# All projections of the causal attention made in its head; two groups' kept where later tables are loaded; last two periods in another order

## Chip, cores and metric

The kernel runs on all 8 cores of one Trainium2 chip, each core computing half of the 512 tokens' outputs of one of 4 sequences. The metric is device time in microseconds (us) of the slowest core. Engines: TensorE (PE; PEld is its weight load), VectorE (DVE), ScalarE (ACT), GpSimd (POOL), SyncE (SP), which issues the DMAs.

## What is computed

Two transformer layers with modulation. Layer 0 is causal attention (16 heads of 8 features, T = 512) and a gated mixture of experts, layer 1 is attention with relative positions and a second mixture. The change lies in the attention of layer 0:

```
h = _layernorm(x, axis=-1) * (1 + ca) + sa
q = (h @ Wq).reshape(b, t, 16, 8) * scale
k = (h @ Wk).reshape(b, t, 16, 8) * scale
v = (h @ Wv).reshape(b, t, 16, 8)
dot = jnp.einsum('bqhd,bkhd->bhqk', q, k)
attn = jax.nn.softmax(jnp.where(causal, dot, -jnp.inf), axis=-1)
x = x + ga * (jnp.einsum('bhqk,bkhd->bqhd', attn, v).reshape(b, t, 128) @ Wo)
```

## The kernel before

`add_causal_attention` works on four groups of four heads. A group's queries and keys are one 128x512 product each (`project_queries`, `project_keys`) into a bank of PSUM. ScalarE rounds the result into `q_hi` or `k_hi` (`round_queries`, `round_keys`), VectorE makes from that and the unrounded result the stacked operand `qst` or `kst` (`stack_queries`, `stack_keys`), and GpSimd spreads the stacked keys over four padded tensors, one a head (`pad_keys`, L766), between steps of its own background work: it splits weights of later stages into two parts (`prepare_weights`, a CAST at L1902 and a TENSOR_TENSOR at L1911 for each piece), fed by SP's `load_raw`.

TensorE then makes scores twice. `scores(g, s)`, eight steps a group, gives VectorE the row maxima (`maximum`, L698). `turn_maxima(g)` transposes them, `add_maxima` adds them to the queries, and `key_scores(g, u)`, twelve steps a group, makes transposed scores with the maxima taken off, which ScalarE puts through the exponential (`exp`, L638). `values(g, j)` multiplies with the values, ScalarE copies the result out (`copy_out`), `sums` turns it, VectorE divides (`normalise`).

Each engine has its own list of instructions and keeps to the order in which they are written; semaphores join them. Of TensorE there is a part ahead (`before`: the first two groups' projections, then eight `scores(0, s)`, each followed by three idle products of `keep_clock`), here called the fill, and then periods p = 0 to 4 (`body`). Period p starts with `turn_maxima(p)` and holds `scores(p+1, ..)`, `key_scores(p, ..)`, `values(p-1, ..)` and, for p = 0 and 1, the projections of group p + 2. Period 4 has only the rest of group 3. Three things make group p + 1 wait: its padded keys (`k_padded`, which `scores(p+1, 0)` needs), its maxima, and the two banks 4 and 5 that `key_scores` shares with ScalarE in turn (`exp_bank`). After period 4 all engines meet at a barrier, and the layer norm `ln0f` follows.

`const_own` and `wqk1` are tables of layer 1; SP loads them during the fill.

Of the kernel before, what the change touches and what calls it, by code (L numbers as in the profile page):

```python
# [405 lines left out]
def add_causal_attention(nc, ps, xT, xP, hT, vall, wqk, wv, output, gate, k, keys, selection, raw_split, start, background):  # L406
# [9 lines left out]
    with ExitStack() as ctx:  # L416
# [5 lines left out]
        key_bank = lambda g: ps[:, (6, 5, 7, 7)[g], :]  # L422
# [28 lines left out]
        exp_bank = lambda u: ps[:, 4 + u % 2, :]  # L451
# [23 lines left out]
        def _(pe):  # L475
            def project_queries(g):
                if g >= 2:
                    pe.wait_ge(qmax_ready, g - 1)
                    pe.wait_ge(k_stacked, g)
                    pe.wait_ge(start["modulation"].ready, 1)  # L480
                pe.matmul(query_bank(g), wqk[:, 0, g, :], hT[:], start=True, stop=True).then_inc(query_done, 1)

            def project_keys(g):
                if g >= 2:
                    pe.wait_ge(q_stacked, g + 1)
                pe.matmul(key_bank(g), wqk[:, 1, g, :], hT[:], start=True, stop=True).then_inc(key_done, 1)

            def project_values():
                pe.wait_ge(k_stacked, 1)
# [26 lines left out]
            def turn_maxima(g):  # L516
                pe.wait_ge(max_ready, NS * (g + 1))
                pe.wait_ge(k_stacked, min(g + 2, NG))
                if g == NG - 1:
                    pe.wait_ge(output.gated_ready, 1)  # L520
# [4 lines left out]
            def key_scores(g, u):  # L525
# [5 lines left out]
                wait_past(pe, exp_ready, g * NST + u - 1)  # L531
# [35 lines left out]
            def idle_products(p, count):  # L567
                if p == NG:
                    keep_clock(pe, k, ps[:, 0, :], count)

            def before():
# [11 lines left out]
            def body(p):  # L583
                now, ahead, more, tail = p < NG, p + 1 < NG, p + 2 < NG, p > 0
# [10 lines left out]
                for u in range(NST):  # L595
# [4 lines left out]
                    if tail:  # L600
# [3 lines left out]
                        elif u == 4:  # L604
                            if p == NG:
                                turn_x()
                            sums(p - 1)
                            idle_products(p, 6)
# [12 lines left out]
        def _(act):  # L621
            def round_queries(g):
                act.wait_ge(query_done, g + 1)
                wait_past(act, q_stacked, g)
                act.copy(q_hi[:], query_bank(g)).then_inc(q_rounded, 1)

            def round_keys(g):
                act.wait_ge(key_done, g + 1)
                wait_past(act, k_stacked, g)
                act.activation(k_hi[:], key_bank(g), ACT.Identity, bias=k["one_row"], scale=1.0).then_inc(k_rounded, 1)  # L630
# [25 lines left out]
            def body(p):  # L656
                now, more, tail = p < NG, p + 2 < NG, p > 0
                if p == NG:
# [12 lines left out]

# [3 lines left out]
        def _(ve):  # L675
            def stack_queries(g):
                ve.wait_ge(q_rounded, g + 1)
                wait_past(ve, scores_ready, NS * (g - 1))
                ve.scalar_tensor_tensor(out=qst[g % 2][:], in0=q_hi[:].bitcast(F32), scalar=k["neg_lo_q"], in1=query_bank(g),
                                        op0=ALU.mult, op1=ALU.add).then_inc(q_stacked, 1)  # L680

            def stack_keys(g):
# [4 lines left out]
                ve.scalar_tensor_tensor(out=kst[g % 3][:], in0=k_hi[:].bitcast(F32), scalar=k["neg_lo_k"], in1=key_bank(g),  # L687
# [47 lines left out]
            def body(p):  # L735
# [6 lines left out]
                if p == NG:  # L742
                    selection.select(ve)
                for s in range(NS):
                    if ahead:
                        maximum(p + 1, s)
                    if p == NG - 2 and s == 5:
                        scale_weights()
# [1381 lines left out]
```

## Time and profile before

| what | value |
|---|---|
| median of 3 runs | 269.5 us (269.42 to 269.64) |
| the profiled execution's own time | 269.79 us |
| span of its slowest core (core 2), the one profiled | 268.0 us |
| spans of the 8 cores | 266.9 to 268.0 us |
| granted TensorE clock, all cores | 1.000 |
| busy: PE, PEld, DVE, ACT, POOL | 251.0, 189.5, 176.6, 144.7, 131.4 us |
| causal attention: first projection to last idle product | 10.75 to 81.31 us |

A timeline row is one run of equal instructions: start, how long from the first start to the last end, engine, line, operation, tiles, count, and in brackets how long the engine had been idle and what ended that. TensorE's instructions overlap, the end of one with the start of the next, so what one costs in a row of others is read from start to start.

### The profile page before, as it was taken

The numbers are of one execution on the slowest core, as the hardware profiler recorded it, in microseconds if no ns is written. First come the engines' busy times: TensorE is split into PE (matmuls) and PEld (weight loads), VectorE is DVE, ScalarE is ACT, GpSimd is POOL, SyncE is SP. The second block draws the span as 40 slices with busy tenths as digits, with TensorE's granted clock in tenths as the row PEclk, the third lists the DMA queues.
The fourth block names the chain that finished last, engine by engine and source line by source line (L and its number), as shares of the span: only waits on it lengthen the run. The fifth ranks groups of instructions, "written<-read, shape, count | busy, mean of one in ns | idle before, by whom it ended". The sixth has DMA issues, their size and how long they took to land. (4 is left out here: it accounts for less than half of the span.)

```text
span 268.0 us, 4902 instructions; the slowest of 8 cores (266.9 to 268.0 us)
## 1 busy us (share of the span) xinstructions
PE 251.0 (94%) x1700; PEld 189.5 (71%) x1700; DVE 176.6 (66%) x424; ACT 144.7 (54%) x271; POOL 131.4 (49%) x193
## 2 busy tenths in 40 slices
PE   7988889798999999999889999999999998899995
PEld 5646556556556678778556776789989884599994
DVE  1577763767126799999795686779858562582563
ACT  4540545535574565356515757746656566578900
POOL 9538968688911199940080387458857400100000
PEclk9999999999999999999999999999999999999999
DMA  6792313321200504000016400000000000000000
GB/s 148 193 216 102 111 50 90 108 81 16 75 0 0 144 20 151 22 2 1 0 39 187 149 0 0 4 0 2 0 5 0 2 0 2 0 2 0 1 0 22
DMA packets 6456, 13.03 MB, mean 49 GB/s; under 512 B 1696, under 2 KB 4000, under 8 KB 6304
## 3 DMA queue, kind: packets, MB, share of 16 engines
q1 hardware_dynamic: 6432, 12.72, 17.2%
q8 instruction: 14, 0.23, 0.4%
q14 instruction: 10, 0.08, 0.1%
HBM read 12.59 MB, written 0.13 MB: 47 GB/s over the span
## 5 line engine op out<-in xcount | busy, mean ns | idle before, releaser
L638 ACT ACTIVATE cau_pT<-ps 128x512 f32<-128x512 f32 (+1 forms) x48 | 24.4, 528 | 28.6 <-PE ps L537 28.2
L1214 DVE CUSTOM_DVE_ANT_0 ps<-ps,rel_diag 128x512 f32<-128x512 f32 x32 | 22.3, 700 | 15.4 <-PE ps L937 14.0
L698 DVE TENSOR_REDUCE cau_negmax<-ps 128x2 f32<-128x256 f32 (+3 forms) x32 | 25.6, 821 | 8.9 <-PE ps L513 8.7
L1118 ACT ACTIVATE rel_probs<-ps,rel_negmax 128x512 f32<-128x512 f32 x32 | 21.9, 689 | 11.7 <-DVE rel_negmax L1214 11.2
L67 PE MATMUL ps<-idle 128*128 128x256 bf16 x163 | 24.7, 291 | 2.7 <-DVE ln_modulated L368 1.2
L1123 ACT COPY rel_pT<-ps 128x512 f32<-128x512 f32 x31 | 18.1, 582 | 11.8 <-PE ps L1018 11.8
L1509 PE MATMUL ps<-h_hi,up_hi 128*128 128x512 f32 (+1 forms) x68 | 24.0, 353 | 0.0
L1911 POOL TENSOR_TENSOR up_lo<-raw,up_hi 128x512 fp32r<-128x512 f32 (+1 forms) x18 | 22.9, 1272 | 1.4
L1511 PE MATMUL ps<-h_hi,up_lo 128*128 128x512 f32 (+1 forms) x68 | 23.1, 340 | 0.0
L1510 PE MATMUL ps<-h_lo,up_hi 128*128 128x512 f32 (+1 forms) x68 | 23.1, 340 | 0.0
L67 PEld LDWEIGHTS ps<-idle 128*128 128x128 bf16 x163 | 16.4, 106 | 7.2 <-DVE ln_modulated L368 1.8
L1018 PE MATMUL ps<-const,rel_probs 128*128 128x128 f32 x128 | 19.2, 274 | 0.1
L1585 ACT CAST m_hid_hi<-m_hidden 128x512 fp32r<-128x512 f32 x17 | 10.6, 621 | 15.2 <-DVE m_hidden L1629 13.9
L983 PE MATMUL ps<-pe,rel_g 128*128 128x132 f32 x128 | 17.2, 276 | 0.0
L1687 PE MATMUL ps<-m_hidden,down 128*128 128x256 f32 x64 | 16.7, 383 | 0.0
L1018 PEld LDWEIGHTS ps<-const,rel_probs 128*128 128x128 f32 x128 | 14.6, 141 | 2.1 <-issue 0.6
L1755 DVE TENSOR_TENSOR m_hidden<-ps,m_acts 128x512 f32<-128x512 f32 x16 | 11.0, 691 | 7.6 <-PE ps L1706 6.3
L1609 DVE TENSOR_TENSOR m_hid_lo<-m_hidden,m_hid_hi 128x512 fp32r<-128x512 f32 x17 | 14.9, 877 | 1.3
L983 PEld LDWEIGHTS ps<-pe,rel_g 128*128 128x128 f32 x128 | 15.6, 190 | 0.1
L1509 PEld LDWEIGHTS ps<-h_hi,up_hi 128*128 128x128 f32 x68 | 12.8, 188 | 2.3 <-ACT m_acts L1597 0.3
L1369 POOL MEMSET r_stack<- 128x512 f32 (+1 forms) x2 | 0.8, 418 | 27.1 <-POOLq L194 27.1
L1511 PEld LDWEIGHTS ps<-h_hi,up_lo 128*128 128x128 f32 x68 | 12.8, 188 | 1.6
(311 smaller groups left out, 668.2 us busy)
## 6 DMA issues: line engine op xcount, KB each, us to landing
raw<-in_up SPq DMA_DIRECT2D x8, 512.0 KB, 4.6
down<-in_down SPq DMA_DIRECT2D x1, 2176.0 KB, 9.7
raw<-in_down SPq DMA_DIRECT2D x2, 512.0 KB, 4.3
const_own<-in_own SPq DMA_DIRECT2D x1, 522.0 KB, 5.4
wqk<-in_wqk SPq DMA_DIRECT2D x1, 512.0 KB, 6.0
raw<-in_pe SPq DMA_DIRECT2D x1, 512.0 KB, 4.2
raw<-in_wp SPq DMA_DIRECT2D x1, 512.0 KB, 4.7
wqk<-in_wqk SPq DMA_DIRECT2D x1, 384.0 KB, 4.3
```

What stands on the lines that cost most here:

```text
L67: pe.matmul(bank[:, 0:TQ], k["idle"][:, 0:P], k["idle"], start=True, stop=True, skip_group_check=True)
L638: act.activation(pT[:, (g * HG + h) % NPT, kind * T:kind * T + w], exp_bank(n)[:, 0:w], ACT.Exp, scale=SCALE).then_inc(exp_ready, 1)
L698: ve.tensor_reduce(negmax[:, i, col:col + QW + 1:QW], ps[:, first:first + 2, 0:(i + 1) * P], AX_X, ALU.max, negate=True).then_inc(max_read ...
L983: mm = pe.matmul(DIAG[:, i, m * REG:(m + 1) * REG], g32[n % 3][:, lo:lo + P], pe_32[:, m, keys], start=True, stop=True, skip_group_check=True)
L1018: tr = pe.transpose(bank[:, jj * TQ + i * P:jj * TQ + (i + 1) * P], probs[:, n % 2, i, j * P:(j + 1) * P], k["ident"])
L1118: act.activation(probs[:, n % 2, i, :], S(i), ACT.Exp, bias=negmax[:, n, i:i + 1], scale=-1.0).then_inc(exp_ready, 1)
L1123: act.copy(pT[:, n % NPT, 2 * half:2 * half + 2, :].rearrange("p j q -> p (j q)"), TURN).then_inc(copied, 1)
L1214: ve.tensor_tensor_reduce(S(i), S(i), diag_of(n, i), -1.0, -NEG, ALU.add, ALU.min, negmax[:, n, i:i + 1]).then_inc(max_ready, 1)
L1509: pe.matmul(out, w_hi, h_hi, start=True, stop=False, skip_group_check=True)
L1510: pe.matmul(out, w_hi, h_lo, start=False, stop=False, skip_group_check=True)
L1511: return pe.matmul(out, w_lo, h_hi, start=False, stop=True, skip_group_check=True)
L1911: pool.tensor_tensor(parts[n][1][:, to], src, rounded.bitcast(F32), ALU.subtract).then_inc(raw_split, 1)
```

## The change

All four groups' projections are made in the fill: groups 2 and 3 take the place of four of the eight triples of idle products, in banks 7 and 6, and the fourth triple goes. ScalarE copies each of these four results to SBUF (semaphore `kept`): the queries and keys of group 2 into `wqk1`, those of group 3 into `const_own`, which are loaded after the causal attention now. ScalarE's rounding and VectorE's stacking for groups 2 and 3 read these copies, at other steps of the periods. The last period but one of the old order (p = 3) and the last are written out by hand: `key_scores` of group 3 uses four banks, `values` of group 2 stand between its steps, the first of group 3's `values` ahead of its last step; `spread_gates`, `select` and `scale_weights` are all in period 3; `turn_x` stands behind `sums`, and ScalarE's table load behind the last `copy_out`. SP's `load_background` loses two loads of 522 and 512 KB, which now stand in the next mixture's queue (`load_all`) behind its first two raw loads.

```diff
+        key_bank = lambda g: ps[:, (6, 5, 6, 6)[g], :]
+        query_source = lambda g: query_bank(g) if g < 2 else start["kept"][2 * g - 4]
+        key_source = lambda g: key_bank(g) if g < 2 else start["kept"][2 * g - 3]
...
+        exp_bank = lambda n: ps[:, 4 + n % 2, :] if n < LAST else ps[:, (4, 5, 0, 3)[(n - LAST) % 4], :]
...
             def project_keys(g):
-                if g >= 2:
-                    pe.wait_ge(q_stacked, g + 1)
+                if g == 2:
+                    pe.wait_ge(k_stacked, 1)
+                elif g == 3:
+                    pe.wait_ge(kept, 2)
...
-                wait_past(pe, exp_ready, g * NST + u - 1)
+                if g < NG - 1 or u < 2:
+                    wait_past(pe, exp_ready, g * NST + u - 1)
+                elif u >= 4:
+                    pe.wait_ge(exp_ready, LAST + u - 3)
...
                     scores(0, s)
-                    keep_clock(pe, k, ps[:, 7, :], 3)
+                    if s in (1, 4):
+                        project_queries(2 + s // 4)
+                    elif s in (2, 5):
+                        project_keys(2 + s // 4)
+                    elif s != 3:
+                        if s > 3:
+                            pe.wait_ge(kept, 3)
+                        keep_clock(pe, k, ps[:, 7, :], 3)
...
+            def last_scores(g):
+                turn_maxima(g)
+                values(g - 1, 0)
+                for u in range(NST):
+                    key_scores(g, u)
+                    if u == 1:
+                        values(g - 1, 1)
+                    elif u == 2:
+                        values(g - 1, 3)
+                    elif u == 3:
+                        values(g - 1, 2)
+                    elif u == 5:
+                        spread_gates()
+                    elif u == 6:
+                        sums(g - 1)
+                    elif u == 10:
+                        values(g, 0)
...
+            def end(g):
+                values(g, 1)
+                values(g, 3)
+                values(g, 2)
+                keep_clock(pe, k, ps[:, 0, :], 4)
+                sums(g)
+                turn_x()
...
-                    if more and u == 3:
-                        project_queries(p + 2)
-                    if more and u == 6:
-                        project_keys(p + 2)
-                    if p == NG - 2 and u == 3:
-                        spread_gates()
...
+                for g in (2, 3):
+                    act.wait_ge(query_done, g + 1)
+                    act.copy(query_source(g), query_bank(g)).then_inc(kept, 1)
+                    act.wait_ge(key_done, g + 1)
+                    act.copy(key_source(g), key_bank(g)).then_inc(kept, 1)
...
-                if p == NG:
-                    load_table(act, k, ACT.Sqrt)
...
-                    if u == 2 and tail:
+                    if u == (4 if p == NG - 1 else 2) and tail:
                         copy_out(p - 1)
+                    if u == 1 and more:
+                        round_keys(p + 2)
...
-                    if u == 6 and more:
-                        round_keys(p + 2)
...
+                if p == NG:
+                    load_table(act, k, ACT.Sqrt)
...
-                ve.scalar_tensor_tensor(out=kst[g % 3][:], in0=k_hi[:].bitcast(F32), scalar=k["neg_lo_k"], in1=key_bank(g),
+                ve.scalar_tensor_tensor(out=kst[g % 3][:], in0=k_hi[:].bitcast(F32), scalar=k["neg_lo_k"], in1=key_source(g),
...
-                if p == NG - 2:
+                if p == NG - 1:
                     ve.wait_ge(*start["flags"])
                     spread_gates()
-                if p == NG:
                     selection.select(ve)
+                    scale_weights()
...
-                    if more and s == 2:
+                    if more and s == 1:
+                        stack_keys(p + 2)
+                    if more and s == 3:
                         stack_queries(p + 2)
-                    if more and s == 5:
-                        stack_keys(p + 2)
...
-                for j in which:
+                for j in which[:2]:
                     load_raw(sp, j)
+                sp.dma_start(wqk[1][:], a["wqk1"].rearrange("p (m g n) -> p m g n", m=2, g=NG)).then_inc(attn_loaded[1], 16)
+                sp.dma_start(const_own[:], a["own"]).then_inc(attn_loaded[1], 16)
+                for j in which[2:]:
+                    load_raw(sp, j)
+                sp.wait_ge(attn_loaded[1], 48)
```

TensorE in the fill, from the second `scores` step on, before (`L509` and `L513` are a `scores` step, `L67` idle products, `L522` is `turn_maxima`):

```order
L509 MATMUL ps<-cau_kst0,cau_qst0 128x256 x2
L513 MATMUL ps<-const_bf 128x128 x2
L67 MATMUL ps<-idle 128x256 x3
L509 MATMUL ps<-cau_kst0,cau_qst0 128x384 x2
L513 MATMUL ps<-const_bf 128x128 x2
L67 MATMUL ps<-idle 128x256 x3
L509 MATMUL ps<-cau_kst0,cau_qst0 128x512 x2
L513 MATMUL ps<-const_bf 128x128 x2
```

The same place now (`L485` projects queries, `L492` keys; `L515` and `L519` are a `scores` step):

```order
L515 MATMUL ps<-cau_kst0,cau_qst0 128x256 x2
L519 MATMUL ps<-const_bf 128x128 x2
L485 MATMUL ps<-h0,wqk0 128x512
L515 MATMUL ps<-cau_kst0,cau_qst0 128x384 x2
L519 MATMUL ps<-const_bf 128x128 x2
L492 MATMUL ps<-h0,wqk0 128x512
L515 MATMUL ps<-cau_kst0,cau_qst0 128x512 x2
L519 MATMUL ps<-const_bf 128x128 x2
```

Group 2's two projections stand where two triples of idle products stood; group 3's stand the same way after the fifth and sixth steps.

ScalarE in period 0, before (`L638` is an exponential, `L654` copies the values, `L625` rounds queries, `L630` keys):

```order
L638 ACTIVATE cau_pT<-ps 128x512 x2
L654 COPY vall<-ps 128x64x8
L638 ACTIVATE cau_pT<-ps 128x512 x2
L625 CAST cau_qhi<-ps 128x512
L638 ACTIVATE cau_pT<-ps 128x256 x2
L638 ACTIVATE cau_pT<-ps 128x512
L630 ACTIVATE cau_khi<-ps,const 128x512
```

The same place now (`L671` is an exponential, `L663` rounds keys, `L692` copies the values, `L658` rounds queries):

```order
L671 ACTIVATE cau_pT<-ps 128x512 x2
L663 ACTIVATE cau_khi<-wqk1,const 128x512
L692 COPY vall<-ps 128x64x8
L671 ACTIVATE cau_pT<-ps 128x512 x2
L658 CAST cau_qhi<-wqk1 128x512
L671 ACTIVATE cau_pT<-ps 128x256 x2
```

The keys' rounding has moved from behind the seventh exponential to ahead of the third, beside the copy of the values, and both roundings read the kept copies.

TensorE at the end, from group 3's eleventh `key_scores` on, before (`L535` and `L537` are a `key_scores` step, `L547` are `values`, `L565` is `turn_x`, `L555` is `sums`):

```order
L535 MATMUL ps<-cau_qmax,up_lo 128x256
L537 MATMUL ps<-const_bf 128x128
L547 MATMUL ps<-cau_pT,vall 32x512 x4
L547 MATMUL ps<-cau_pT,vall 32x384 x4
L547 MATMUL ps<-cau_pT,vall 32x128 x4
L547 MATMUL ps<-cau_pT,vall 32x256 x4
L565 MATMUL ps<-const,xP 128x128 x4
L555 MATMUL ps<-const,cau_o 128x128 x4
L67 MATMUL ps<-idle 128x256 x6
```

The same place now (`L545` and `L547` are a `key_scores` step, `L557` are `values`, `L565` is `sums`, `L575` is `turn_x`):

```order
L557 MATMUL ps<-cau_pT,vall 32x512 x4
L545 MATMUL ps<-cau_qmax,up_lo 128x256
L547 MATMUL ps<-const_bf 128x128
L557 MATMUL ps<-cau_pT,vall 32x384 x4
L557 MATMUL ps<-cau_pT,vall 32x128 x4
L557 MATMUL ps<-cau_pT,vall 32x256 x4
L67 MATMUL ps<-idle 128x256 x4
L565 MATMUL ps<-const,cau_o 128x128 x4
L575 MATMUL ps<-const,xP 128x128 x4
```

The first of group 3's `values` has moved ahead of the last `key_scores`, and `sums` and `turn_x` have changed places.

## Rows read from the trace of the kernel before

**Rows 1.** The page's slices: granted TensorE clock, tenths of full speed

```profile
PEclk9999999999999999999999999999999999999999
```

**Rows 2.** Timeline of PE, start and fill: start, us, engine, line, operation, count [idle]

```profile
1.08 4.45 PE L67 MATMUL ps<-idle 128*128 128x256 bf16 x20 [1.08 <-DVE eps L1916]
...
12.54 1.02 PE L481 MATMUL ps<-h,wqk 128*128 128x512 f32 x2
13.40 1.02 PE L486 MATMUL ps<-h,wqk 128*128 128x512 f32 x2
...
23.38 0.66 PE L522 MATMUL ps<-const,cau_negmax 128*128 128x128 f32 x4 [0.99 <-DVE cau_negmax L698]
```

**Rows 3.** Timeline of DVE in the fill: the third maximum

```profile
16.77 0.96 DVE L698 TENSOR_REDUCE cau_negmax<-ps 128x2 f32<-128x768 f32 x1 [0.22 <-PE ps L513]
```

**Rows 4.** Timeline of PE: starts of periods 1 and 2

```profile
37.33 0.66 PE L522 MATMUL ps<-const,cau_negmax 128*128 128x128 f32 x4
38.12 0.47 PE L511 MATMUL ps<-up_lo,cau_qst 128*128 128x256 f32 x2
...
53.11 0.66 PE L522 MATMUL ps<-const,cau_negmax 128*128 128x128 f32 x4
53.91 0.47 PE L511 MATMUL ps<-up_lo,cau_qst 128*128 128x256 f32 x2
```

**Rows 5.** Timeline of ACT: rounding in period 0, and the end

```profile
33.80 0.69 ACT L630 ACTIVATE cau_khi<-ps,const 128x512 fp32r<-128x512 f32 x1 [1.68 <-PE ps L486]
...
77.28 1.28 ACT L61 ACT_TABLE_LOAD   x1
...
79.20 0.59 ACT L643 COPY cau_o<-ps 128x512 f32<-128x512 f32 x1 [0.42 <-PE ps L547]
```

**Rows 6.** Timeline of POOL: pad_keys(2), a piece that waits for its load, pad_keys(3)

```profile
35.40 2.61 POOL L766 CAST up_lo<-cau_kst 32x512 fp32r<-32x512 f32 x4 [1.87 <-DVE cau_kst L687]
...
48.51 0.61 POOL L1902 CAST pe_hi<-raw 128x512 fp32r<-128x512 f32 x1 [2.21 <-DMA raw<-in_pe]
...
51.19 2.62 POOL L766 CAST up_lo<-cau_kst 32x512 fp32r<-32x512 f32 x4 [0.72 <-DVE cau_kst L687]
```

**Rows 7.** Line L1192: count, ns min/median/max, first and last start, form

```profile
L1192 DVE SCALAR_TENSOR_TENSOR rel_kst<-rel_khi,const,rel_ks x4: 743/838/1117, 146.8 to 181.3; 128x512 fp32r<-128x512 f32 x4
```

**Rows 8.** Line L1902 from 80 to 120 us: the same columns

```profile
L1902 POOL CAST up_hi<-raw x9: 609/895/960, 94.4 to 113.3; 128x512 fp32r<-128x512 f32 x8, 128x256 fp32r<-128x256 f32 x1
```

**Rows 9.** Timeline of PE: period 3 and the end of the attention

```profile
66.75 0.60 PE L522 MATMUL ps<-const,cau_negmax 128*128 128x128 f32 x4
67.29 1.71 PE L547 MATMUL ps<-cau_pT,vall 128*32 128x512 f32 x16
68.93 0.50 PE L535 MATMUL ps<-cau_qmax,up_lo 128*128 128x512 f32 x1
...
69.31 0.48 PE L535 MATMUL ps<-cau_qmax,up_lo 128*128 128x512 f32 x1
...
70.58 0.50 PE L535 MATMUL ps<-cau_qmax,up_lo 128*128 128x384 f32 x2
...
71.02 0.48 PE L535 MATMUL ps<-cau_qmax,up_lo 128*128 128x384 f32 x2
...
72.88 0.38 PE L535 MATMUL ps<-cau_qmax,up_lo 128*128 128x256 f32 x1
...
73.15 0.50 PE L535 MATMUL ps<-cau_qmax,up_lo 128*128 128x512 f32 x1
...
76.77 2.36 PE L547 MATMUL ps<-cau_pT,vall 128*32 128x512 f32 x32
79.06 1.16 PE L565 MATMUL ps<-const,xP 128*128 128x128 f32 x8
80.05 0.60 PE L555 MATMUL ps<-const,cau_o 128*128 128x128 f32 x4
80.49 0.82 PE L67 MATMUL ps<-idle 128*128 128x256 bf16 x6
```

More of the change, by code:

```diff
@@ L476, in project_queries @@
             def project_queries(g):
-                if g >= 2:
-                    pe.wait_ge(qmax_ready, g - 1)
-                    pe.wait_ge(k_stacked, g)
-                    pe.wait_ge(start["modulation"].ready, 1)
+                if g == 2:
+                    pe.wait_ge(q_stacked, 1)
+                elif g == 3:
+                    pe.wait_ge(kept, 1)
                 pe.matmul(query_bank(g), wqk[:, 0, g, :], hT[:], start=True, stop=True).then_inc(query_done, 1)
             def project_keys(g):
-                if g >= 2:
-                    pe.wait_ge(q_stacked, g + 1)
+                if g == 2:
+                    pe.wait_ge(k_stacked, 1)
+                elif g == 3:
+                    pe.wait_ge(kept, 2)
                 pe.matmul(key_bank(g), wqk[:, 1, g, :], hT[:], start=True, stop=True).then_inc(key_done, 1)
             def project_values():
-                pe.wait_ge(k_stacked, 1)
+                pe.wait_ge(kept, 4)
                 for i in range(NB):
@@ L517, in turn_maxima @@
                 pe.wait_ge(max_ready, NS * (g + 1))
-                pe.wait_ge(k_stacked, min(g + 2, NG))
-                if g == NG - 1:
-                    pe.wait_ge(output.gated_ready, 1)
+                if g == 0:
+                    pe.wait_ge(kept, 3)
+                elif g == 1:
+                    pe.wait_ge(start["modulation"].ready, 1)
                 for i in range(NB):
@@ L580, in before @@
                     scores(0, s)
-                    keep_clock(pe, k, ps[:, 7, :], 3)
+                    if s in (1, 4):
[4 more added lines that the diff above has]
+                        if s > 3:
+                            pe.wait_ge(kept, 3)
+                        keep_clock(pe, k, ps[:, 7, :], 3)
[23 more added lines that the diff above has]
+                turn_x()
             def body(p):
+                if p >= NG - 1:
+                    last_scores(p) if p < NG else end(p - 1)
+                    return
                 now, ahead, more, tail = p < NG, p + 1 < NG, p + 2 < NG, p > 0
@@ L622, in round_queries @@
             def round_queries(g):
-                act.wait_ge(query_done, g + 1)
+                act.wait_ge(*((query_done, g + 1) if g < 2 else (kept, 4)))
                 wait_past(act, q_stacked, g)
-                act.copy(q_hi[:], query_bank(g)).then_inc(q_rounded, 1)
+                act.copy(q_hi[:], query_source(g)).then_inc(q_rounded, 1)
             def round_keys(g):
@@ L678, in stack_queries @@
                 wait_past(ve, scores_ready, NS * (g - 1))
[L679 removed]
+                ve.scalar_tensor_tensor(out=qst[g % 2][:], in0=q_hi[:].bitcast(F32), scalar=k["neg_lo_q"], in1=query_source(g),
                                         op0=ALU.mult, op1=ALU.add).then_inc(q_stacked, 1)
@@ L1865, in load_background @@
             for dst, n in ((gate_w[0], "gate0"), (gate_w[1], "gate1"), (bias_r[0], "bias0"), (bias_r[1], "bias1"), (ln_gb, "ln_gb"), (bv, "bv"),
-                           (wv[1], "wv1"), (const_own, "own")):
+                           (wv[1], "wv1")):
                 sp.dma_start(dst[:], a[n]).then_inc(late_loaded, 16)
@@ L1970, in build_program @@
                 banks, handover = add_causal_attention(nc, ps, xT, xP, h0, vall, wqk[0], wv[0][:], output0, mod(0, 2), k, keys, selection, raw_split,
-                                                       {"sync": load_background, "loaded": attn_loaded[0], "first_loaded": first_loaded, "flags": (late_loaded, 16 * 11), "constants": const_loaded,
-                                                        "round": round_constants, "rounded": rounded, "modulation": mod0},
+                                                       {"sync": load_background, "loaded": attn_loaded[0], "first_loaded": first_loaded, "flags": (late_loaded, 16 * 10), "constants": const_loaded,
+                                                        "round": round_constants, "rounded": rounded, "modulation": mod0,
+                                                        "kept": [wqk[1][:].rearrange("p m g n -> p (m g n)")[:, i * T:(i + 1) * T] for i in range(2)] + [const_own[:, i * T:(i + 1) * T] for i in range(2)]},
                                                        lambda pool: prepare_weights(pool, in_attn0))
```

23 lines of the change are left out of this document (7 added, 16 removed).

## Prediction

> **What bounds the kernel now.** I read the spans and clocks first: eight cores within 1.1 us of each other, so one core's trace stands for all, and the granted clock is full in every slice [rows 1]. Then TensorE's timeline, as the busy shares put it at 94%. It is to be read from start to start, and for its brackets: in the causal attention TensorE waits only briefly, but in places that repeat. The fill ends when VectorE has its last maximum, with 0.99 us of waiting [rows 2], and a period starts when the maxima of the group before are done. Then GpSimd's timeline: `scores(g, 0)` stands behind `turn_maxima` by 0.79 and 0.80 us [rows 4], of which the four transposes take 0.54 [rows 9]; the rest is the wait for `pad_keys`, which ends at 35.40 + 2.61 = 38.01 and 51.19 + 2.62 = 53.81 [rows 6], 0.1 us before these scores start. So in the first periods three engines stand close together, and taking work from one uncovers the next. In period 3 there is no next group: TensorE and ScalarE pass two banks back and forth, and TensorE's products are thin (below).
>
> Nothing behind 81.31 us is changed but for loads. Each stage there starts at a barrier, so what the attention gains or loses should pass to the end as it is.
>
> **The fill.** A projection costs 13.40 - 12.54 = 0.86 us in a row of others [rows 2], and a triple of idle products half of 0.82, or 0.41 [rows 9]. Each exchange costs TensorE 0.45. Two of the four show. The queries of group 2 come ahead of the third `scores`, for which VectorE was already waiting, 0.22 us [rows 3]: all 0.45 pass on to it, and to everything that it does next, the stacking of group 1's keys among it, and so to GpSimd. The keys of group 3 come ahead of the seventh `scores`, right behind a step that waits for VectorE: 0.45 again. The other two fall while VectorE is busy with long maxima and a stacking. Fill: +0.90 (bounds 0.45 and 1.80, for one and for all four). ScalarE's four copies (0.59 each by the copy in [rows 5]) stand in time in which it only waits for period 0. SP's queue in the fill loses two loads, for which nothing here waited.
>
> **Periods 0 and 1.** Each loses two projections, 1.72 us of TensorE's own time. In period 0 ScalarE's rounding of keys, 0.69 [rows 5], now stands ahead of the third exponential, beside the copy of the values, and TensorE's fifth `key_scores` needs that exponential: +0.69. Sum at `turn_maxima(1)`: 0.90 - 1.72 + 0.69 = -0.13, or 37.2 us. So nearly all of the first saving is paid back at once. Period 1 from its first scores took 53.11 - 38.12 = 14.99 [rows 4], less 1.72 is 13.27. With its first scores at 37.2 + 0.54 = 37.7, `turn_maxima(2)` comes at 51.0, and TensorE could start `scores(3, 0)` at 51.6 against 53.91.
>
> **What takes that.** GpSimd. Its work is the same, in the same order. What it gains are the waits for the stacked keys, 1.87 and 0.72 [rows 6], since these are ready early now; what it keeps is the 2.21 us for a load that its own progress releases [rows 6]; what it loses is the 0.45 of the fill. And the stacking of groups 2 and 3 reads two big operands from SBUF now, where one came from PSUM. The trace has that form elsewhere: L1192, same operation and size, both inputs in SBUF, takes 743 ns at best and 1117 at worst [rows 7], so the step itself is no shorter. In the one stage where VectorE has such operations beside GpSimd's splitting, the same CAST that takes 609 ns at best has a median of 895 [rows 8]: 0.29 to 0.35 us more (960 at worst). Of the four stackings one should fall into the 2.21 us in which GpSimd waits anyway: 3 x 0.35 = 1.05 (bounds 0 and 1.40, and a rival below). `pad_keys(3)` ends at 53.81 - 1.87 - 0.72 + 0.45 + 1.05 = 52.72, and `scores(3, 0)` starts at 52.8: **-1.1**. TensorE waits about 1.2 us there, so the queries, keys and maxima have that much cover, and a little more or less in periods 0 and 1 changes nothing. If GpSimd met no stall (51.7), TensorE's 51.6 would be next.
>
> The Trainium skill ("SBUF — State Buffer", section "Who interferes with whom") says that a VectorE instruction with two SBUF inputs and a GpSimd instruction that reads SBUF exclude each other for a whole instruction. It speaks against this change; the two rows agree in direction, with a part of an instruction's length and not the whole; the whole is rival B.
>
> **Period 2** keeps its work but for the gate steps, which move to period 3. What it gains by that, period 3 pays: left out of both.
>
> **Period 3 and the end.** Before: from 66.75 to the end of the idle products at 80.49 + 0.82 = 81.31, 14.56 us. What TensorE has to do now, in a row [rows 9]: transposes 0.54; group 2's `values` 2.29 (the same four products as group 3's, 76.77 to 79.06); twelve `key_scores`, four of each of three kinds, 0.38 + 0.44 + 0.27 (68.93 to 69.31, 70.58 to 71.02, 72.88 to 73.15), 4.36; two `sums` 0.44 each (80.05 to 80.49); group 3's `values` 2.29; the copy out, from 79.06 to 79.20 + 0.59 = 79.79 [rows 5], 0.73; `turn_x` 0.99 (79.06 to 80.05). Sum 12.08. Before, 2.4 us of waiting stood in this chain: exponentials in two banks. With four banks, and `values` between the steps, most of it should go; I keep 0.8 (bounds 0.3 and 2.0) for the start, the copy ahead of the first `sums` and the last exponentials. 12.9 against 14.56: **-1.65**. The four idle products stand under the copy. The table load, 1.28 us [rows 5], now runs behind the last copy; under it stand `sums` and `turn_x`, 1.43, so it costs nothing but would be next.
>
> **The loads** of `wqk1` and `const_own`, one MB, stand behind two raw loads of the mixture and ahead of a third that waits for GpSimd. Nothing needs them before layer 1. Nothing.
>
> **Sum:** -1.1 - 1.65 = -2.75. The profiled execution took 269.79 us, 1.79 over its span; 269.79 - 2.75 = 267.04. The median lies 0.29 below the profiled one: **266.7 us**. For the likeliest case alone, with GpSimd's bounds (0.35 either side of 1.05, or 1.05 less) and the end's (0.5 less, 1.2 more): 265.6 to 268.2.
>
> **Rivals.**
>
> A. *GpSimd meets no stall.* `scores(3, 0)` at 51.7, -2.2, and with the end -3.85: 265.7. For it: the shortest of the four L1192 took 743 ns [rows 7], so not each of them meets GpSimd. Against it: their median is 838, and the CAST's [rows 8] is far from its shortest.
>
> B. *A stall is a whole instruction.* By that rule a stacking holds GpSimd for all of its 0.74 us, four times: 2.97 instead of 1.05, `scores(3, 0)` at 54.7, +0.8. With the end -0.85: 268.6. Against it: the CAST beside such operations lost 0.35 at most, not 0.74.
>
> C. *The end stays as long.* ScalarE, with 12 exponentials and a copy, or VectorE, which now has the gates, the selection and `normalise` of group 2 in one row ahead of group 3's `values`, takes the place of the two banks. Then only GpSimd's part is left: -1.1, 268.4. For it: these VectorE steps read SBUF too, beside GpSimd's splitting. Against it: they have eight `key_scores` of time.
>
> D. *Slower: the clock falls.* The new wait of 1.2 us ahead of `scores(3, 0)` is longer than any that stands in this stage now (0.99 [rows 2]), and of the eight triples of idle products three are left. The first twenty idle products of the program took 4.45 us, 0.22 each [rows 2], where later six take 0.82, 0.14 each [rows 9]: work at the lower level costs 1.6 times as much. If all of period 2, some 12.8 us, ran so, +7.6: 274.4; it turns the sign if more than 4.6 us of work run so. Against it: after every wait in this trace the clock stays full [rows 1], and real products replace the idle ones.
>
> E. *Nothing is gained.* The waits only change place: a stage behind it was waiting for something with a time of its own, or GpSimd's pace, stalls and loads give back both parts: 269.5. Against it: barriers follow, and no load starts by the clock.
>
> **How the numbers follow.** Chances: the forecast 0.60, A 0.14, B 0.07, C 0.08, D 0.04, E 0.07. 0.2% is 0.54 us, about what a measurement of this kernel can tell from no change, so "same" is 268.96 to 270.04. Forecast, A, B and C lie under it: 0.89 less a little for the tails of B and C, 0.87; same E and those tails, 0.08; slower D and a share of E, 0.05. The range takes the forecast, A and most of C: 265.2 (A with the end at its best) to 268.4.
>
> **What would show it.** In the profile after: `turn_maxima(0)` some 0.9 later, at 24.3; `turn_maxima(1)` near 37.2; ahead of `scores(3, 0)` a wait for GpSimd of about 1 us, and its start at 52.8; stackings of groups 2 and 3 longer than 0.75 us and single CASTs near 0.95 beside them; from there `turn_maxima(3)` 12.8 later, and 12.9 from it to the last `turn_x`; waits for exponentials in period 3 nearly gone; everything behind shifted by the same 2.7. Wrong it would be if `scores(3, 0)` waits for VectorE instead, if period 3 shows waits for VectorE's gates, or if the clock drops below full.

## The result and the profile after

The changed kernel took **267.54 us** (266.96 to 268.58; an eleventh run, with a lower clock on one core, took 270.04) against 269.54 of the kernel before; the ratio is 0.993 (0.9916 to 0.9944). The forecast was 266.7 with a range of 265.2 to 268.4: the time lies in the range, 0.84 above its point. Points of TensorE's timeline, counted from the first projection (which started at 10.75 us before and 10.22 after) on the profiled core:

| | before | after | change | forecast |
|---|---|---|---|---|
| `turn_maxima(0)` | 12.63 | 13.91 | +1.28 | +0.90 |
| `turn_maxima(1)` | 26.58 | 27.97 | +1.39 | -0.13 |
| `turn_maxima(2)` | 42.36 | 41.14 | -1.22 | -2.1 |
| `scores(3, 0)` | 43.16 | 42.16 | -1.00 | -1.1 |
| `turn_maxima(3)` | 56.00 | 54.74 | -1.26 | as above |
| first product behind the attention | 70.91 | 68.76 | -2.15 | -2.75 |

TensorE's timeline after (as [rows 2, 4, 9]; `L485` projects queries, `L515` and `L517` are scores, `L529` is `turn_maxima`, `L545` `key_scores`, `L557` `values`, `L570` the gates, `L565` `sums`, `L575` `turn_x`):

```profile
15.12 1.08 PE L485 MATMUL ps<-h,wqk 128*128 128x512 f32 x2
16.13 0.44 PE L515 MATMUL ps<-cau_kst,cau_qst 32*128 32x384 f32 x2
...
24.13 0.66 PE L529 MATMUL ps<-const,cau_negmax 128*128 128x128 f32 x4 [0.99 <-DVE cau_negmax L736]
...
30.42 0.35 PE L545 MATMUL ps<-cau_qmax,up_hi 128*128 128x256 f32 x1 [0.99 <-ACT cau_pT L671]
...
34.91 0.62 PE L517 MATMUL ps<-up_hi,cau_qst 128*128 128x384 f32 x2 [1.10 <-DVE cau_negmax L736]
35.37 0.28 PE L519 MATMUL ps<-const_bf 128*128 128x128 bf16 x2
35.47 0.48 PE L545 MATMUL ps<-cau_qmax,up_hi 128*128 128x384 f32 x2
35.80 0.28 PE L547 MATMUL ps<-const_bf 128*128 128x128 bf16 x2
35.89 0.71 PE L517 MATMUL ps<-up_hi,cau_qst 128*128 128x512 f32 x2
...
38.19 0.60 PE L529 MATMUL ps<-const,cau_negmax 128*128 128x128 f32 x4
...
51.36 0.60 PE L529 MATMUL ps<-const,cau_negmax 128*128 128x128 f32 x4
52.38 0.47 PE L517 MATMUL ps<-up_lo,cau_qst 128*128 128x256 f32 x2 [0.41 <-issue]
...
65.49 1.06 PE L557 MATMUL ps<-cau_pT,vall 128*32 128x512 f32 x8
66.49 0.50 PE L545 MATMUL ps<-cau_qmax,up_lo 128*128 128x512 f32 x1
...
70.70 0.65 PE L570 MATMUL ps<-cau_wog,ones 128*128 128x256 f32 x2
71.00 0.58 PE L545 MATMUL ps<-cau_qmax,up_lo 128*128 128x512 f32 x1
...
77.14 0.66 PE L565 MATMUL ps<-const,cau_o 128*128 128x128 f32 x4 [0.16 <-ACT cau_o L676]
77.63 1.06 PE L575 MATMUL ps<-const,xP 128*128 128x128 f32 x8
```

A projection among scores costs 1.01 from start to start (15.12 to 16.13), not the 0.86 that it costs among its like [rows 2]. In period 0 TensorE now waits 0.99 for an exponential and 1.10 for a maximum, and the two projections that it lost there bring nothing: the period takes 14.06 us, where it took 13.95. VectorE's timeline shows why the maximum is late (`L736` are maxima, `L725` and `L717` the stackings of keys and queries):

```profile
16.83 0.96 DVE L736 TENSOR_REDUCE cau_negmax<-ps 128x2 f32<-128x768 f32 x1 [0.81 <-PE ps L519]
...
21.87 2.20 DVE L736 TENSOR_REDUCE cau_negmax<-ps 128x2 f32<-128x768 f32 x2 [0.67 <-PE ps L519]
...
29.63 1.11 DVE L725 SCALAR_TENSOR_TENSOR cau_kst<-cau_khi,const,wqk 128x512 fp32r<-128x512 f32 x1
...
32.68 1.84 DVE L717 SCALAR_TENSOR_TENSOR cau_qst<-cau_qhi,const,wqk 128x512 fp32r<-128x512 f32 x1
```

And GpSimd's beside it (`L1942` and `L1951` are the two steps of its background work, `L802` the pads):

```profile
30.27 1.60 POOL L1951 TENSOR_TENSOR up_lo<-raw,up_hi 128x512 fp32r<-128x512 f32 x1
...
32.70 1.27 POOL L1951 TENSOR_TENSOR up_lo<-raw,up_hi 128x512 fp32r<-128x512 f32 x1
34.04 2.96 POOL L802 CAST up_lo<-cau_kst 32x512 fp32r<-32x512 f32 x4
...
43.98 1.61 POOL L1951 TENSOR_TENSOR up_lo<-raw,up_hi 128x512 fp32r<-128x512 f32 x1
...
47.31 0.93 POOL L1942 CAST pe_hi<-raw 128x512 fp32r<-128x512 f32 x1 [1.72 <-DMA raw<-in_pe]
...
49.67 2.61 POOL L802 CAST up_lo<-cau_kst 32x512 fp32r<-32x512 f32 x4
```

The stacking at 32.68 took 1.84 where the forecast had 0.74 [rows 7]: it ended 1.84 - 1.29 = 0.55 us after GpSimd's TENSOR_TENSOR, as if it had stood still for most of that instruction; such an instruction is called held below. In the same execution core 2 had the two the other way round: there the stacking took its 0.73, and GpSimd's step 1.83 instead of 1.27. On both cores the two instructions start within 0.04 us of each other.

VectorE on core 2:

```profile
32.66 0.73 DVE L717 SCALAR_TENSOR_TENSOR cau_qst<-cau_qhi,const,wqk 128x512 fp32r<-128x512 f32 x1
```

GpSimd on core 2:

```profile
32.70 1.83 POOL L1951 TENSOR_TENSOR up_lo<-raw,up_hi 128x512 fp32r<-128x512 f32 x1
```

So cores differ, as they did not before: `turn_maxima(1)` fell at 26.56 to 26.58 on all eight cores of the kernel before, and falls at 26.9 (core 2) or at 28.0 (the other seven) after. On core 2, period 0 took 12.97 us, almost exactly the 1 us less that the forecast had. Behind it they differ too: on cores 1, 2 and 4 `scores(3, 0)` waits for GpSimd's pads, but on the other five it follows `turn_maxima(2)` by 0.36 us, without a wait, as TensorE is late from period 0 (`turn_maxima(2)` at 41.15 to 41.53, and 40.58 on core 2).

The second thing that the profiled execution does not show is in the list of clocks. In 17 runs of the changed kernel (these and the repetition below) 10 of 136 cores had a mean granted clock of 0.987 to 0.994 and, as a rule, a span some 1.5 us longer; the slowest core sets the time. The 8 runs without such a core, called undisturbed below, have a median of 267.4, the other 9 of 268.4. Executions in which several cores of a die ran at a lower clock throughout, 15 us longer or more, are left out of all numbers here. None of the 42 runs of the kernel before that are listed with their clocks had such a core.

### The profile page after: what moved, and what is told of

It is laid out like the page before. It is cut to its first block and busy times, and to the rows that moved or that the text cites. A ratio compares the mean times of both kernels' runs of the same rounds, so it can differ in the third digit from the quotient of the medians.

```text
span 265.2 us, 4869 instructions; the slowest of 8 cores (264.1 to 265.2 us)
## 1 busy us (share of the span) xinstructions
PE 249.0 (94%) x1683; PEld 188.1 (71%) x1683; DVE 180.3 (68%) x424; ACT 146.6 (55%) x275; POOL 133.0 (50%) x193
## 5 line engine op out<-in xcount | busy, mean ns | idle before, releaser
L671 ACT ACTIVATE cau_pT<-ps 128x512 f32<-128x512 f32 (+1 forms) x48 | 24.1, 530 | 24.5 <-PE ps L547 24.5
L736 DVE TENSOR_REDUCE cau_negmax<-ps 128x2 f32<-128x256 f32 (+3 forms) x32 | 25.7, 822 | 8.1 <-PE ps L519 7.8
L67 PE MATMUL ps<-idle 128*128 128x256 bf16 x146 | 22.0, 293 | 2.6 <-DVE ln_modulated L368 1.2
L1951 POOL TENSOR_TENSOR up_lo<-raw,up_hi 128x512 fp32r<-128x512 f32 (+1 forms) x18 | 23.6, 1309 | 1.4
L67 PEld LDWEIGHTS ps<-idle 128*128 128x128 bf16 x146 | 15.0, 107 | 7.4 <-issue 2.0
```

Source lines behind the costliest of these rows:

```text
L67: pe.matmul(bank[:, 0:TQ], k["idle"][:, 0:P], k["idle"], start=True, stop=True, skip_group_check=True)
L671: act.activation(pT[:, (g * HG + h) % NPT, kind * T:kind * T + w], exp_bank(n)[:, 0:w], ACT.Exp, scale=SCALE).then_inc(exp_ready, 1)
L736: ve.tensor_reduce(negmax[:, i, col:col + QW + 1:QW], ps[:, first:first + 2, 0:(i + 1) * P], AX_X, ALU.max, negate=True).then_inc(max_read ...
L1951: pool.tensor_tensor(parts[n][1][:, to], src, rounded.bitcast(F32), ALU.subtract).then_inc(raw_split, 1)
```

## Experiments

**Theory 1:** the end gives 1.1 to 1.2 us, GpSimd's earlier pads 1.0; what the projections save in period 0 goes to stackings that now have both inputs in SBUF and are held by GpSimd. Rivals: another cause of the 1.84, an end that needs the projections' part. **Theory 2:** where TensorE now waits over 1 us, its clock falls on single cores, the forecast's case D in small. Rival: such falls come by themselves.

**The changed kernel again.**

> The changed kernel once more, for more times and a profile on the same chip as the experiments beside it. Theory 1 (the part at the end gives 1.1 to 1.2 us, GpSimd's earlier pads give 1.0, and what the projections save in period 0 is eaten there): 267.3 us as the median of undisturbed runs. Theory 2 (what TensorE does in the fill and period 0 lets the clock of a single core fall in some runs): about half of the runs show one core at a granted clock near 0.994 with a span longer by 0.5 to 1.5 us, so the median is 0.2 to 0.6 above the undisturbed one.

Measured: 267.68 us, 0.9934 (0.9919 to 0.9949); 3 of its 6 runs have a core near 0.994. Its profile holds two such cores. Spans and clocks of some of its cores:

```profile
core 4: 264.4 us, clock 0.999
core 5: 266.5 us, clock 0.994
...
core 7: 266.7 us, clock 0.994
```

TensorE's timeline of core 5:

```profile
35.05 0.86 PE L517 MATMUL ps<-up_hi,cau_qst 128*128 128x384 f32 x2 [1.11 <-DVE cau_negmax L736]
35.72 0.44 PE L519 MATMUL ps<-const_bf 128*128 128x128 bf16 x2
35.91 0.77 PE L545 MATMUL ps<-cau_qmax,up_hi 128*128 128x384 f32 x2
36.49 0.44 PE L547 MATMUL ps<-const_bf 128*128 128x128 bf16 x2
36.68 1.20 PE L517 MATMUL ps<-up_hi,cau_qst 128*128 128x512 f32 x2
...
39.89 0.60 PE L529 MATMUL ps<-const,cau_negmax 128*128 128x128 f32 x4
```

Three stretches of that core (from and to, length, PE busy with its count, granted clock, DMA share, GB/s):

```profile
20.00:34.00 14.00, 11.80 (x84) 1.00 0.18 43
35.50:37.50 2.00, 2.00 (x10) 0.50 0.01 2
39.00:50.00 11.00, 9.99 (x88) 1.00 0.39 123
```

The same products that took 0.48 and 0.71 above take 0.77 and 1.20 here, at a clock of 0.50, which is 1.2 GHz, right behind the 1.11 us of waiting for VectorE. `turn_maxima(1)` came 1.56 later than on the other held cores. Core 7 fell at the other place, behind 1.05 us of waiting ahead of `scores(3, 0)`:

```profile
52.45 0.57 PE L517 MATMUL ps<-up_lo,cau_qst 128*128 128x256 f32 x2 [1.05 <-issue]
...
53.02 0.78 PE L517 MATMUL ps<-up_lo,cau_qst 128*128 128x256 f32 x2
...
53.97 2.74 PE L557 MATMUL ps<-cau_pT,vall 128*32 128x512 f32 x16
```

**One input in PSUM.**

```diff
-ve.scalar_tensor_tensor(out=qst[g % 2][:], in0=q_hi[:].bitcast(F32), scalar=k["neg_lo_q"], in1=query_source(g), op0=ALU.mult, op1=ALU.add)
+ve.scalar_tensor_tensor(out=two(qst[g % 2][:]), in0=two(q_hi[:].bitcast(F32)), scalar=k["neg_lo_q"],
+                        in1=TURNED[:, T // 2:].unsqueeze(1).broadcast_to([P, 2, T // 2]), op0=ALU.mult, op1=ALU.max)
```

The same for the keys, both for groups 2 and 3 alone; `two` splits 512 columns into two halves.

> The changed kernel, but the four stackings of groups 2 and 3 take their second input from a bank of PSUM (the turned maxima, the same size) instead of the kept copy in SBUF, so only one input lies in SBUF, as before the change; groups 2 and 3 thus compute with other numbers, and the output is not the reference's. Theory 1 (in SBUF both, a stacking and a reading GpSimd instruction hold each other for as long as the instruction lasts): no stacking takes over 0.85 us where one took 1.84, VectorE's maxima in period 0 come up to 1.1 earlier, and what that gives in time is 0.3 to 1.0 us if VectorE paces period 0, none if GpSimd's pads still set scores(3, 0) later. Rival (the 1.84 us have another cause, such as a wait for the rounding): it stays as long here, and the time is that of the changed kernel.

Measured: **266.24 us**, 0.9875 (0.9861 to 0.9889), and 266.11 to 266.36 in all runs. VectorE's four stackings on core 3:

```profile
29.63 0.74 DVE L736 SCALAR_TENSOR_TENSOR cau_kst<-cau_khi,const,ps 128x512 fp32r<-128x512 f32 x1
...
32.66 0.74 DVE L722 SCALAR_TENSOR_TENSOR cau_qst<-cau_qhi,const,ps 128x512 fp32r<-128x512 f32 x1
...
42.36 0.75 DVE L736 SCALAR_TENSOR_TENSOR cau_kst<-cau_khi,const,ps 128x512 fp32r<-128x512 f32 x1 [3.03 <-ACT cau_khi L663]
...
45.90 0.74 DVE L722 SCALAR_TENSOR_TENSOR cau_qst<-cau_qhi,const,ps 128x512 fp32r<-128x512 f32 x1
```

All 32 stackings of the eight cores take 0.73 to 0.75; in the changed kernel they take 0.73 to 1.86. `turn_maxima(1)` is at 26.85 to 26.87 on every core, `turn_maxima(2)` at 40.0 instead of 40.6 to 41.5. So the second SBUF input is the cause, and it costs 267.4 - 266.2 = 1.1 to 1.2 us undisturbed, a little over what was expected. (The edit also writes `max` for `add` and reads one half of the bank twice; the stackings take as long as one that isn't held.) GpSimd is freed as well: its pads of group 3 end at 40.2 to 41.1, where they ended at 41.4 to 42.1. No core's clock fell.

**Half the piece.**

```diff
-piece_of = lambda n: CHUNK // 2 if n == "wp" else CHUNK
+piece_of = lambda n: CHUNK // 2 if n in ("wp", "up0", "pe") else CHUNK
-PIECES = 5
+PIECES = 10
```

> The changed kernel with GpSimd's pieces of two tables (up0 and pe) half as wide, 256 columns, so twice as many instructions, each about half as long. Theory 1 (a stacking with both inputs in SBUF is held until the GpSimd instruction beside it ends): the longest stacking falls from 1.84 us to at most 0.75 + 0.7, and the cores' turn_maxima(1), which falls on one of two times 1.1 us apart in the changed kernel, lies at most 0.6 apart; GpSimd pays for its starts, some 0.05 to 0.1 for each of 20 more instructions, 1 to 2 us, so scores(3, 0) comes later: 267 to 268.5. Rival (a hold lasts a fixed time, not the instruction's): 1.84 stays.

Measured: 273.96 us, 1.0158 (1.0134 to 1.0182). VectorE's longest stacking, on core 0:

```profile
51.34 1.21 DVE L717 SCALAR_TENSOR_TENSOR cau_qst<-cau_qhi,const,const_own 128x512 fp32r<-128x512 f32 x1
```

1.21 instead of 1.86, so the hold goes with the length of GpSimd's instruction; `turn_maxima(1)` lies within 0.26 on all cores. The size was missed: GpSimd loses far more (its pads of group 2 start at 26.7 to 27.0 instead of 23.8 to 24.4), TensorE waits for them 1.7 to 2.2 us, and behind that the clock falls on every core (0.981 to 0.994). TensorE of core 1:

```profile
40.16 0.47 PE L517 MATMUL ps<-up_lo,cau_qst 128*128 128x256 f32 x2 [2.19 <-issue]
```

**Each part alone.** `reorder_only` has the projections as before, `kept_only` the end as before, `two_banks` is `reorder_only` with

```diff
-exp_bank = lambda n: ps[:, 4 + n % 2, :] if n < LAST else ps[:, (4, 5, 0, 3)[(n - LAST) % 4], :]
+exp_bank = lambda n: ps[:, 4 + n % 2, :]
```

and the old wait for the exponential but one.

> The part at the end alone: projections, roundings, stackings and loads as before, only periods 3 and 4 in the new order. Theory 1: 1.1 to 1.2 us faster than before, 268.3; turn_maxima(3) comes as before but for the gate steps taken out of period 2, so 0.2 to 0.3 of the gain lies there. The prediction's own step was 1.65, 267.9. Theory 2, by which the fill and period 0 make the clock fall: no core below 0.998 in any run, and all times within 0.3 us of each other.

> The projections' part alone: all in the fill, two groups' kept, but periods 3 and 4 in the old order. Theory 1: scores(3, 0) comes 1.0 earlier than before, nothing else is kept: 268.5 undisturbed. A rival says that the two parts depend on each other (the end gains only since it starts with other work behind it): then this one is no faster than before, 269.5. Theory 2: some of its runs show one core near 0.994, as in the changed kernel.

> The reorder alone, but key_scores of group 3 in two banks as before instead of four, with the old waits for the exponentials; the order of values, gates and sums is the new one. If the four banks are what takes the waits out of period 3 (the prediction's step): 0.5 us or more of the reorder's 1.2 is lost, 269.0 or more. If the values between the steps cover the exponentials, as ScalarE needs 0.38 to 0.6 us for each: 268.4 to 268.6, the same as the reorder with four.

Measured: the reorder 268.39, 0.9954 (0.9942 to 0.9967), no clock below 0.999; the projections 268.50, 0.9968 (0.9955 to 0.998), 268.4 in the six runs without a fallen clock and 269.3 in four others. Undisturbed each part gives some 1.2, 2.4 in all, where both together gave 2.2: they hardly depend on each other. With two banks 269.07, 0.9983 (0.9974 to 0.9992): the banks are 0.6 to 0.8 of the reorder's 1.2 (0.56 by the two profiles, at the first product of `ln0f`), the order of the work the rest. Its one wait for an exponential behind another product in period 3:

```profile
74.61 0.50 PE L537 MATMUL ps<-cau_qmax,up_lo 128*128 128x384 f32 x2 [0.24 <-ACT cau_pT L660]
```

**Projections placed elsewhere.**

```diff
-if s in (1, 4): project_queries(2 + s // 4)
-elif s in (2, 5): project_keys(2 + s // 4)
+if s in (2, 4): project_queries(1 + s // 2)
+elif s in (3, 7): project_keys(2 + s // 7)
```

> The changed kernel with the four projections at other places of the fill: behind the third, fourth, fifth and eighth scores step instead of the second, third, fifth and sixth, and the three triples of idle products behind the first, second and seventh. Theory 1 (the fill's +1.28 us comes from two projections standing where VectorE waits for the next scores): turn_maxima(0) comes 0.9 to 1.3 earlier, 12.6 to 13.0 after the first projection, and so much of it as GpSimd's pads let pass reaches the end: 266.3 to 267.0. Rival (the fill has that much more work wherever it stands): turn_maxima(0) stays at 13.9, and the time at 267.3 to 267.7.

Measured: 267.21, 0.9914 (0.9886 to 0.9941); 267.1 without a fallen clock. `turn_maxima(0)` at 13.31: half of the fill's 1.28 goes, less than expected. And `turn_maxima(1)` stands at 26.55 to 26.58 on all cores: VectorE's second stacking still starts beside GpSimd's TENSOR_TENSOR, 0.03 to 0.04 us ahead of it, but on every core it is now GpSimd that is held (1.83 to 1.85), and the stacking takes 0.73 or 0.74. `scores(3, 0)` then waits for the pads, at 41.3 to 41.9.

**That wait filled, and taken away.** `values_first`, in period 2:

```diff
 turn_maxima(2)
+values(1, 0)
 scores(3, 0)
 scores(3, 1)
-values(1, 0)
 values(1, 1)
```

> The changed kernel with values(1, 0) ahead of scores(3, 0) instead of behind it and the next scores step, so TensorE has 0.9 us of work where it waits for GpSimd's pads, 0.4 to 1.6 us from core to core. Theory 1: of that wait 0.4 to 0.9 goes: 266.6 to 267.0. Rival: VectorE's maxima of group 3 set period 2, so scores(3, 0) must not come later, and it does on the cores with a short wait: 267.3 to 267.6. Theory 2: no clock falls behind this place any more, but still in period 0.

Measured: 267.29, 0.9915 (0.9889 to 0.9942), 267.1 without a fallen clock (two of six runs had one): `turn_maxima(3)` comes 13.28 to 13.30 after `turn_maxima(2)` on all cores, where it came 12.94 to 13.93. So the cores that waited gain and the others lose, as the rival says. `pads_early`:

```diff
-for g in range(2, NG):
-    for _ in range(2 * PIECES):
+for g, pieces in ((2, PIECES), (3, PIECES - 1)):
+    for _ in range(2 * pieces):
         next(tasks, None)
-    pool.wait_ge(raw_split, PIECES * (g - 1))
+    pool.wait_ge(raw_split, PIECES * (g - 2) + pieces)
     pad_keys(g)
```

> The changed kernel with GpSimd's pads of group 3 behind nine of its pieces instead of ten, ahead of the piece that waits 1.72 us for its load. Theory 1 (the pads set the start of scores(3, 0) on the cores without a hold in period 0, and cost the others nothing): scores(3, 0) follows turn_maxima(2) by 0.36 us on every core instead of 0.36 to 1.66, and what remains is the difference that held stackings make between cores: 266.8 to 267.1 undisturbed, 0.2 to 0.5 below the changed kernel. Rival (VectorE's maxima set period 2 anyway): turn_maxima(3) stays where it is, 267.3 to 267.6.

Measured: 267.42, 0.9925 (0.9912 to 0.9939), no faster than the changed kernel; three of its five runs have a core at 0.994. `scores(3, 0)` does follow `turn_maxima(2)` by 0.36 on every core, but on seven cores that `turn_maxima` comes at 41.5 (41.1 to 41.5 in the changed kernel): the moved pads now stand beside a stacking, which takes 1.13.

**Idle products in the waits.**

```diff
+pe.wait_ge(v_copied, 1)
+keep_clock(pe, k, TAIL, 3)
 key_scores(0, 4)
...
+pe.wait_ge(start["modulation"].ready, 1)
+keep_clock(pe, k, TURNED, 5)
 scores(1, 6)
...
+pe.wait_ge(o_normed, 2)
+keep_clock(pe, k, TAIL, 5)
 scores(3, 0)
```

> The changed kernel with idle products in TensorE's three waits: 3 ahead of the fifth key_scores of period 0 (behind the copy of the values), 5 ahead of scores(1, 6), 5 ahead of scores(3, 0), 13 times 0.14 us, which only fill waits on the cores that wait and cost up to 1 us on those that don't. Theory 2 (the clock falls since TensorE stands still there): no run shows a core below 0.998, and the spread of the times falls from 1.6 to under 0.6 us, at a median of 267.2 to 267.6. Rival (the clock falls whatever TensorE does there, since chip and core are disturbed in some runs): a core near 0.994 in about half of the runs, and the median at 267.6 to 268.0.

Measured: 267.83, 0.9931 (0.9907 to 0.9956). No core of its six runs is below 0.998, where three or four of the changed kernel's would be, by its 10 of 136. The maximum is waited for as long, but with work in it. TensorE of core 4:

```profile
33.87 0.71 PE L67 MATMUL ps<-idle 128*128 128x256 bf16 x5
...
35.16 0.61 PE L517 MATMUL ps<-up_hi,cau_qst 128*128 128x384 f32 x2 [0.58 <-DVE cau_negmax L745]
```

The products cost more than expected, 0.4 against the undisturbed runs, so the median gains nothing; the spread, expected under 0.6, is 1.0 (one run of 268.64, without a fall).

**Both placements.** The edits of `fill_placed` and `pads_early` together.

> Both edits at once: the four projections behind the third, fourth, fifth and eighth scores step, and the pads of group 3 behind nine pieces. Theory 1: in the first of these turn_maxima(2) came 40.27 us after the first projection on all cores, and the waits ahead of scores(3, 0), 0.65 to 1.3, were all that was left of GpSimd: scores(3, 0) at 40.6, turn_maxima(3) at 53.2 to 53.5, and 266.2 to 266.5 undisturbed, faster than both kernels. Theory 2: one wait of 0.98 us is left in period 0, ahead of the fifth key_scores, so some runs still show a core near 0.994.

Measured: **265.88 us** (265.64 to 266.1), 0.9865 (0.9852 to 0.9879) of the kernel before, and faster than the changed kernel by 1.7. All eight cores agree again within 0.07 at every point, `turn_maxima(3)` stands at 53.2, and no clock fell in its four runs, though some falls were expected. TensorE's two largest waits that are left in periods 0 to 2, on core 0:

```profile
30.26 0.35 PE L545 MATMUL ps<-cau_qmax,up_hi 128*128 128x256 f32 x1 [0.98 <-ACT cau_pT L671]
...
46.73 0.51 PE L517 MATMUL ps<-up_lo,cau_qst 128*128 128x256 f32 x2 [0.70 <-DVE cau_negmax L736]
```

And the second stacking with GpSimd's step beside it, on the same core:

```profile
32.83 0.73 DVE L717 SCALAR_TENSOR_TENSOR cau_qst<-cau_qhi,const,wqk 128x512 fp32r<-128x512 f32 x1
...
32.87 1.84 POOL L1951 TENSOR_TENSOR up_lo<-raw,up_hi 128x512 fp32r<-128x512 f32 x1
```

So the two engines still meet, on all eight cores, and the stacking wins by a start of 0.03 to 0.04 us. The gain hangs on that: four runs and one profile show it, and what a small shift would do to it was not tested.

## Why the prediction was right, and where not

The time lies in the range, and both terms of the sum came with their sign, -1.00 for -1.1 and -1.15 for -1.65. The first came in part by luck, and one step of the way to it failed.

**The fill: mis-sized.** Where and why was right: two of the four exchanges pass to VectorE, ahead of the third and the seventh scores, whose maxima now wait 0.81 and 0.67 (0.22 before the third [rows 3], nothing before the seventh): 0.59 + 0.67 of the +1.28. But an exchange costs 1.01 - 0.42 = 0.59, not 0.45, as a projection between scores costs more than among its like: +1.28, not +0.90.

**Period 0: the step that failed.** Less 1.72, more 0.69 came out, in sum, on the cores where the stacking of group 2's queries was not the one held (12.97 against 13.95). But the forecast charged the meeting of VectorE and GpSimd to GpSimd alone, 0.35 a time, and gave VectorE's side nothing: a little more or less in periods 0 and 1 was to be covered by the wait of 1.2 us ahead of `scores(3, 0)`. The runs show that either may be held: 1.84 - 0.74 = 1.10 for VectorE, beside a step of 1.27, or 1.83 - 1.27 = 0.56 for GpSimd, beside a stacking of 0.73. That is rival B's mechanism with another engine paying, and it had a chance of 0.07. The trace of before had shown VectorE's side. [rows 8] gives GpSimd's CASTs of the stage from 94 us on; VectorE's operation with both inputs in SBUF there, in the same stage and after GpSimd's splitting had ended (count, ns min/median/max, first and last start):

```profile
L1609 DVE TENSOR_TENSOR m_hid_lo<-m_hidden,m_hid_hi x8: 803/1105/1190, 94.8 to 112.7; 128x512 fp32r<-128x512 f32 x8
...
L1609 DVE TENSOR_TENSOR m_hid_lo<-m_hidden,m_hid_hi x9: 691/693/695, 115.1 to 130.9; 128x512 fp32r<-128x512 f32 x9
```

So VectorE lost 0.41 at the median there, more than GpSimd's CAST. The Trainium skill ("SBUF — State Buffer", section "Who interferes with whom") says that the ports which the two share are an exclusive lock, and that the order of issue decides who blocks. The stackings of cores 1 and 2 agree with the lock: the one held loses all but 0.17 us of the other's instruction (1.10 of 1.27, 0.56 of 0.73). The order of issue they don't show, as by the trace the stacking starts first on both.

**GpSimd's part: right in size on the profiled core, by errors that offset.** `scores(3, 0)` came 1.0 earlier (forecast 1.1), with a wait of 0.66 for the pads ahead of it (forecast 1.2). GpSimd met four holds there, on the TENSOR_TENSOR at 30.27, the pads of group 2, the TENSOR_TENSOR at 43.98 and the CAST at 47.31: 0.33 + 0.35 + 0.33 + 0.32 = 1.33, for 1.05. The fill took 0.63 from it, for 0.45 (its pads of group 1 start that much later), and the waits for stacked keys gave back 2.45, for 2.59. Against these 0.6 us too much stands the wait for the load, which the forecast kept at 2.21 and which was 1.72: 0.49 that the forecast did not have. That is luck, as this wait differs from core to core, 1.15 to 2.24 before and 0.86 to 1.78 after, and before, a later wait for the stacked keys hid it. And on five of the eight cores (nine of sixteen with the repetition) TensorE itself, late from period 0, sets `scores(3, 0)`: there the cover of 1.2 us was gone.

**Period 2 and the end: mis-sized.** Gates apart, 1.65 was forecast; -0.26 in period 2 and -0.89 behind it make 1.15. The term was the one for `values`: group 2's, cut into four, cost 2.72 (1.00, 0.79, 0.36, 0.57) instead of the 2.29 of one row, and group 3's, cut into two, 2.43 (1.00, 1.43) instead of 2.29; 0.57, and so all of the missing 0.5. The waits did go: 0.16 ahead of `sums` is what is left, and the table load cost nothing. By `two_banks`, the banks are half to two thirds of it.

**Rival D, in part.** The forecast gave it 0.04 and 7.6 us, since the clock stays full behind every wait of [rows 1]. Its price was read from the program's first products, and these ran at a full granted clock by the profile; what a lower clock costs is shown by the runs, 0.77 against 0.48 and 1.20 against 0.71, 1.6 to 1.7 times as much. The clock fell on single cores, in half of the runs, for products that then cost 1.6 us more. On all four profiled cores with a single fall (the two above, one of `kept_only`, one of `values_first`) TensorE had waited 1.05 to 1.12 us right before it. Such a wait is not enough: the profiles of the changed kernel, of `kept_only` and of the three with moved work hold 32 of 1.05 to 1.12 us, and behind 28 of them the clock stayed full. But of the 44 runs of these five kernels 20 had a fallen core, and none of the 28 of the five variants whose longest wait in the attention is 0.99 us (`psum_in`, `reorder_only`, `two_banks`, `clock`, `best1`), and none of the 42 of the kernel before. So the falls go with these waits, and `clock`, which fills them, has none; why the clock falls behind one of eight and not behind the others is open. This is worth some 0.2 of the median: 267.4 without it, 2.2 under before, against the forecast's 2.75.

## What to carry to other kernels

Moving an operand from PSUM to SBUF can cost more than the work saved if another engine is reading SBUF beside it: look at what GpSimd does in the same microsecond, at both engines' rows where the trace has such a pair already, and at whether cores agree with each other. A wait in an engine that is covered by a later one may not be free if it lets TensorE stand still: here the clock fell behind one in eight of such waits over 1 us. And a gain held by several engines comes out only when all their orders are moved: two placements that gave 0.3 and nothing alone gave 1.5 undisturbed together.

## What was not expected of the hardware

Who is held turns on less than the trace tells apart: a stacking that starts 0.02 us ahead of GpSimd's step took 1.84 us, one 0.04 ahead 0.73, and over the 64 cores of eight profiles it starts 0.00 to 0.04 ahead where it is held and 0.03 to 0.05 ahead where it is not. Even an operation of 128x2 with two SBUF inputs is held: the modulation's `L109` took 1.20 us in the changed kernel, until a TENSOR_TENSOR of 1.28 us ended, 0.58 before, and 0.36 beside pieces of half the width. And a fall of the clock on one core of eight is enough to move the kernel's time.
